# Transposing the attention probabilities by DMA in place of TensorE

## The edit

The normalised probabilities go to a buffer of their own (`probs`, fp32, one tile), and are split there into two fp16 parts in SBUF (`split`, also one tile): the high part by ScalarE, the low part by VectorE. SyncE issues two transposing DMAs per tile, from `split` into `PT`, the operand of the product with VW. TensorE's ten transposes and their PSUM banks are gone. The product, and the residual behind it, come one step later, and the passes are high by high, high by low, low by high. VectorE's low split moves from the head of its step to a place behind the scaled maxima. The loads of the first expert weights are issued one per step between the transposes.

```diff
+        early_words = wkv1_early[:].rearrange("p i c s n -> p (i c s n)")
+        probs = early_words[:, 2 * D:2 * D + HKP]
+        split = early_words[:, 2 * D + HKP:2 * D + 2 * HKP].bitcast(F16).rearrange("p (a n) -> p a n", a=2)
...
-            FIRST, LAST = -5 if combine else -4, T + 2
+            FIRST, LAST = -5 if combine else -4, T + 3
...
+            def landed(eng, arrived, t, par, half):
+                if not isinstance(t, int) or t >= 0:
+                    eng.wait_ge(arrived[par], 16 * half + 16)
...
+                    def transpose(t, par):
+                        sp.wait_ge(phi_done, t + 1)
+                        wait(sp, pv_done, t - 1)
+                        sp.dma_start(PT[:, par, 0], split[:, 0], transpose=True).then_inc(hi_in[par], 16)
+                        sp.wait_ge(plo_done, t + 1)
+                        sp.dma_start(PT[:, par, 1], split[:, 1], transpose=True).then_inc(lo_in[par], 16)
+                    for t in range(T):
+                        if layer == 0 and t == 0:
+                            for q in range(2):
+                                w1_load(sp, 0, q)
+                        if layer == 0 and t + 2 < N1:
+                            w1_load(sp, (t + 2) // 2, t % 2)
+                        transpose(t, t % 2)
...  VectorE, step s
-                        if ok(s - 2):
-                            t = s - 2
-                            dve.wait_ge(phi_done, t + 1)
-                            nc.vector.scalar_tensor_tensor(
-                                out=PT[:, par, 1].rearrange("p j n -> p (j n)"), in0=pT, scalar=PS,
-                                in1=PT[:, par, 0].rearrange("p j n -> p (j n)"),
-                                op0=ALU.mult, op1=ALU.subtract).then_inc(plo_done, 1)
...
                         if ok(s + 1):
                             for b in range(2):
                                 scaled_maximum(s + 1, odd, b)
+                        if ok(s - 2):
+                            t = s - 2
+                            dve.wait_ge(phi_done, t + 1)
+                            landed(dve, lo_in, t - 1, odd, pair - 1 - odd)
+                            nc.vector.scalar_tensor_tensor(out=split[:, 1], in0=probs, scalar=PS, in1=split[:, 0],
+                                                           op0=ALU.mult, op1=ALU.subtract).then_inc(plo_done, 1)
...  ScalarE, step s
                         if ok(s - 1):
                             t, q = s - 1, 1 - par
-                            act.wait_ge(tp_done, t + 1)
-                            wait(act, pv_done, t - 1)
-                            nc.scalar.activation(PT[:, q, 0].rearrange("p j n -> p (j n)"), pT, ACT.Copy,
-                                                 scale=PS).then_inc(phi_done, 1)
+                            act.wait_ge(nrm_done, t + 1)
+                            wait(act, plo_done, t)
+                            landed(act, hi_in, t - 1, par, pair - 1)
+                            nc.scalar.activation(split[:, 0], probs, ACT.Copy, scale=PS).then_inc(phi_done, 1)
...  GpSimd, step s
                             pool.wait_ge(rec_done, s + 1)
-                            z = S[:, par, 0:HK].rearrange("p (h k) -> p h k", k=SK)
-                            nc.gpsimd.tensor_tensor(z, z, srec[:, par, :].unsqueeze(2).to_broadcast([P, H, SK]),
+                            wait(pool, plo_done, s)
+                            nc.gpsimd.tensor_tensor(probs[:, 0:HK].rearrange("p (h k) -> p h k", k=SK),
+                                                    S[:, par, 0:HK].rearrange("p (h k) -> p h k", k=SK),
+                                                    srec[:, par, :].unsqueeze(2).to_broadcast([P, H, SK]),
                                                     ALU.mult).then_inc(nrm_done, 1)
...  TensorE, step s
-                        if ok(s - 1):
-                            t = s - 1
-                            pe.wait_ge(nrm_done, t + 1)
-                            wait(pe, plo_done, t)
-                            for j in range(J):
-                                last = nc.tensor.transpose(pT[:, j * P:(j + 1) * P], S[:, odd, j * P:(j + 1) * P], ident[:])
-                            last.then_inc(tp_done, 1)
...
-                        if ok(s - 2):
-                            t = s - 2
-                            pe.wait_ge(plo_done, t + 1)
+                        if ok(s - 3):
+                            t = s - 3
+                            landed(pe, hi_in, t, odd, pair - 1 - odd)
                             wait(pe, epi_done, t)
                             n = 0
-                            for pp, pv in ((0, 0), (1, 0), (0, 1)):
+                            for pp, pv in ((0, 0), (0, 1), (1, 0)):
+                                if pp:
+                                    landed(pe, lo_in, t, odd, pair - 1 - odd)
                                 for j in range(J):
-                                    last = nc.tensor.matmul(pO, PT[:, par, pp, j, :], VW[:, pv, b2, j, :],
+                                    last = nc.tensor.matmul(pO, PT[:, odd, pp, j, :], VW[:, pv, b2, j, :],
                                                             start=(n == 0), stop=(n == 3 * J - 1))
```

More of the change, by code:

```diff
@@ L259, in gpsimd @@
                 nc.gpsimd.memset(VB0, 0.0).then_inc(s_c, 1)
-                nc.gpsimd.memset(S[:, :, HK:HKP], 0.0).then_inc(s_c, 1)
+                nc.gpsimd.memset(probs[:, HK:HKP], 0.0).then_inc(s_c, 1)
                 nc.gpsimd.memset(minus_half, -0.5).then_inc(s_c, 1)
@@ L408, in attention @@
             nrm_done = sem(name + "_normalised")
-            tp_done = sem(name + "_p_transposed")
+            hi_in = [sem(name + f"_p_hi_transposed_{q}") for q in range(2)]
+            lo_in = [sem(name + f"_p_lo_transposed_{q}") for q in range(2)]
             phi_done = sem(name + "_p_hi")
@@ L422, in attention @@
             pS = banks[:, 1:4, :]
-            pT = banks[:, 4:7, :].rearrange("p a b -> p (a b)")[:, 0:HKP]
             pO = banks[:, 7, 0:D]
@@ L463, in _ @@
                     sync_before(sp)
-                    if layer == 0:
-                        w1_loads(sp)
-                    else:
+                    if layer != 0:
                         ffn_loads(sp)
+                    def transpose(t, par):
[11 more added lines that the diff above has]
+                        transpose(t, t % 2)
                     sync_after(sp)
@@ L506, in step @@
                                 dve.wait_ge(comb_done, s + 5)
-                        if ok(s - 3):
-                            t = s - 3
+                        if ok(s - 4):
+                            t = s - 4
                             dve.wait_ge(pv_done, t + 1)
@@ L564, in step @@
                         if ok(s):
-                            wait(act, tp_done, s - 1)
+                            wait(act, nrm_done, s - 1)
                             for h in range(H):
@@ L660, in scores, with step @@
                         last.then_inc(sc_done, 1)
-                    def step(s, par, b1, b2):
+                    def step(s, par, pair, b1, b2):
                         odd = 1 - par
@@ L696, in batches @@
                     def batches(s):
-                        return min(max(s + 1, 0), T - 1) // TB, min(max(s - 2, 0), T - 1) // TB
+                        return min(max(s + 1, 0), T - 1) // TB, min(max(s - 3, 0), T - 1) // TB
                     tensor_before(pe)
@@ L710, in _ @@
                                 for k in range(2):
-                                    step(2 * i + (s + k), (s + k) % 2, *batches(s))
+                                    step(2 * i + (s + k), (s + k) % 2, i + (s + k) // 2, *batches(s))
                             s += 2 * n
                         else:
-                            step(s, s % 2, *batches(s))
+                            step(s, s % 2, s // 2, *batches(s))
                             if s in tail:
@@ L818, in flamingo_kernel, with w1_load @@
         s_slot = sem("slot_table")
-        def w1_loads(sp):
+        def w1_load(sp, i, par):
             rows = a["L0_ffn_W1"].rearrange("e (c p) (h n) -> p (e c) h n", p=P, h=2)
[L824 to L836, removed]
+            dst = (raw_last1 if par and isinstance(i, int) and i == N1 // 2 - 1 else
+                   piece_a32[:, bass.ds(2 * i + (par + 1), 1), :].rearrange("p a n -> p (a n)"))
+            wait(sp, s_w1[par], 16 * i)
+            sp.dma_start(dst, rows[:, bass.ds(i, 1), par, :].rearrange("p a n -> p (a n)")).then_inc(s_w1[par], 16)
         def w1_piece(q):
@@ L1487, in vector @@
                         nc.vector.tensor_scalar(ln_gamma, ln_gamma, (1.0 + EPS) ** -0.5, None, ALU.mult).then_inc(s_l1b, 1)
-                nc.vector.memset(S[:, :, HK:HKP], 0.0).then_inc(s_l1b, 1)
+                        nc.vector.memset(probs[:, HK:HKP], 0.0).then_inc(s_l1b, 1)
             def tensor(pe):
@@ L1796, in weights, with first_x @@
```

(2 more changed lines are left out.)

## The program it belongs to

```python
# layer 0; layer 1 has an affine layernorm, and heads of 64
logits = jnp.einsum('bhqd,bhkd->bhqk', qh, k) * scale
attn = jax.nn.softmax(logits, axis=-1)
values = jnp.einsum('bhqk,bhkd->bhqd', attn, v)
out = values @ W_o + b_o
...
x = x + jnp.tanh(g_xattn[0]) * _L0_xattn_ref(_layernorm(x, axis=-1), ctx_1024, ...)
```

## Baseline

| | |
|---|---|
| time, median of 3 | 1287.52 us (1286.69 to 1287.94) |
| the profiled execution: its time, its span | 1288.54 us, 1286.8 us |
| PE, DVE, ACT, POOL busy, share of the span | 88%, 73%, 52%, 45% |
| 120 to 200 us (attention of layer 0): PE, DVE, ACT, POOL busy | 80.00, 79.23, 78.05, 62.42 of 80 us |
| 980 to 1040 us (attention of layer 1): PE, DVE, ACT, POOL busy | 59.73, 59.64, 39.48, 54.66 of 60 us |
| ten transposes of the probabilities in one step, on PE | 1.25 us |

### Its profile

The page is one execution under the profiler, slowest core; times in us unless marked ns, Lnnn a source line. Parts: engine busy times, 40 slices in busy tenths (PEclk is TensorE's granted clock), DMA queues, the critical chain, the costliest instruction groups (busy, mean ns, idle before and its releaser), DMA issues. The chain is left out here.

```text
span 1286.8 us, 29530 instructions
## 1 busy us (share of the span) xinstructions
PE 1136.8 (88%) x8932; PEld 910.2 (71%) x8933; DVE 937.3 (73%) x1836; ACT 668.2 (52%) x1799; POOL 577.0 (45%) x664
## 2 busy tenths in 40 slices
PE   6699999975049999999999999896899999977897
PEld 4478888843039989888988888694677777754443
DVE  4799999887965555555555555265899999976997
ACT  2499999837513323233323333253566666645775
POOL 4677777557611111111111111125899999730100
PEclk9799999978559999999999999998899999989999
DMA  5250000065012211111111112303111111000001
GB/s 169 83 172 10 1 1 1 1 204 189 0 50 87 57 45 49 49 49 49 49 49 45 48 45 48 103 20 67 34 34 34 33 34 34 17 1 1 34 33 66
DMA packets 51178, 67.33 MB, mean 52 GB/s; under 512 B 6708, under 2 KB 41648, under 8 KB 50993
## 3 DMA queue, kind: packets, MB, share of 16 engines
q1 hardware_dynamic: 44209, 47.69, 11.5%
q0 software_dynamic: 6912, 18.88, 5.4%
HBM read 47.95 MB, written 18.61 MB: 52 GB/s over the span
## 5 line engine op out<-in xcount | busy, mean ns | idle before, releaser
L1299 ACT ACTIVATE work<-banks,b_cols 128x256 f32<-128x256 f32 x312 | 131.0, 471 | 300.1 <-PE banks L1237 300.1
L572 ACT ACTIVATE work<-banks,nmax 128x77 f32<-128x77 f32 x1024 | 228.9, 388 | 0.2
L1237 PE MATMUL banks<-work,region_a 128*128 128x256 f16 x1872 | 225.7, 274 | 0.9 <-DVE work L1310 0.9
L691 PE MATMUL banks<-region_b,work 128*128 128x256 f16 x1920 | 222.3, 274 | 3.3 <-DVE x_res L511 3.3
L1252 PE MATMUL banks<-region_b,work 128*128 x1872 | 223.3, 273 | 0.0
L691 PEld LDWEIGHTS banks<-region_b,work 128*128 128x128 f16 x1920 | 188.8, 98 | 26.2 <-DVE work L499 2.9
L1237 PEld LDWEIGHTS banks<-work,region_a 128*128 x1872 | 183.9, 98 | 23.9 <-issue 1.2
L1252 PEld LDWEIGHTS banks<-region_b,work 128*128 128x128 f16 x1872 | 181.5, 98 | 20.3
L1317 DVE CAST work<-work 128x512 f16<-128x512 f32 x156 | 66.2, 424 | 151.7 <-ACT work L1299 151.5
L625 POOL TENSOR_TENSOR work<-work,srec 128x1232 f32<-128x1232 f32 x64 | 143.9, 2248 | 42.5 <-DVE srec L545 42.5
L1203 POOL COPY idx_ring<-slot_token 128x2 int32 (+1 forms) x41 | 7.5, 183 | 334.0 <-PE banks L1226 307.4
(11 more groups left out here) (223 smaller groups left out, 1729.9 us busy)
## 6 DMA issues: line engine op xcount, KB each, us to landing
ys<-work SPq DMA_DIRECT2D x39, 256.0 KB, 2.1
region_a<-in_L_ffn_W SPq DMA_DIRECT2D x31, 256.0 KB, 2.9
region_b<-in_L_ffn_W SPq DMA_DIRECT2D x7, 1024.0 KB, 8.1
x_res<-in_x SPq DMA_DIRECT2D x4, 1024.0 KB, 11.0
xs<-region_b SPq DMA_DIRECT2D x8, 512.0 KB, 3.7
out<-x_res SPq DMA_DIRECT2D x8, 512.0 KB, 2.9
wkv_early<-in_L_xattn_w_kv SPq DMA_DIRECT2D x6, 256.0 KB, 3.4
work<-xs,idx_ring POOLq DMA_INDIRECT x80, 2.8
```

What stands on the lines that cost most here:

```text
L572: nc.scalar.activation(S[:, par, h * SK:(h + 1) * SK], pS[:, b, at:at + SK], ACT.Exp, bias=nmax[:, par, h:h + 1], scale=softmax_scale).the ...
L691: last = nc.tensor.matmul(pO, PT[:, par, pp, j, :], VW[:, pv, b2, j, :], start=(n == 0), stop=(n == 3 * J - 1))
L1237: last = nc.tensor.matmul(banks[:, b, (f % 2) * TT:(f % 2) * TT + TT], wA[:, bass.ds(e, 1), o:o + P].rearrange("p a m -> p (a m)"), xgT[:, ...
L1299: nc.scalar.activation(hf[:, b % 2, k * TT:(k + 1) * TT], banks[:, b, k * TT:(k + 1) * TT], ACT.Gelu, bias=b1f[:, bass.ds(e * FC + (2 * b ...
```

## Measured

Run time went up by 25.1%.

The kernel takes 1611.78 us (median of 4 runs, 1605.72 to 1614.86) where the one before takes 1287.73 us: a ratio of 1.2507, with a 95% interval of 1.2472 to 1.2542. That is 324 us more.

The account below looks back on a forecast made before the run. The prediction took a tile-to-tile loop of waits in both attentions as the bound: 31 turns of 3.8 us more and 31 of 4.2 make 248 us on 1287.5, plus 25 us for clock, forecast 1560 us, range 1490 to 1690.

Parts of the forecast that it names:

- The direction and the mechanism: Whole kernel: slower, chance 0.94, through a loop of waits per tile from the single probabilities buffer and the late low split.
- Layer 0: Attention of layer 0: loop members sum to 8.9 us, about 10.0 with small operations; 31 turns of 3.8 us more.
- the small operations and hand-offs: Layer 0 loop: an estimated 1.1 us per turn on top of the 8.9 us of named members.
- Layer 1: Attention of layer 1: about 12.1 us per turn, 31 turns of 4.2 us more.
- GpSimd's three operations for the next x: Layer 1 loop: the transpose of the next x waits for three operations of 0.72 us behind the normalisation.
- The clock term: TensorE, idle for much of a step, may be granted less clock; its scores are in the loop; 25 us added.
- The transfers: Between tiles: the 10 us there should cover two transfers of 0.33 MB; no row timed a transposing one.
- The other side: Early low split keeps the loop open; lighter TensorE shortens layer 1 some 0.3 us a step, about 1278 us; faster 0.04.

## Afterwards

### Why the prediction was right, and where a term of it was not

**The main cause, as measured.** The change makes the kernel 324 us slower because it closes a loop of waits from tile to tile. The normalised probabilities have one buffer, so GpSimd may not normalise tile t+1 until VectorE has done the low split of tile t; VectorE does that split only behind the maxima of tile t+3; these need scores, and the scores need exponentials that ScalarE starts only behind the high split of tile t, which needs the normalisation of tile t, and that one waited for the low split of tile t-1 in the same way. Ahead of its normalisations GpSimd now idles for 391 us until a low split ends; before the change no such idle time hung on a low split. With the low split moved back to the head of VectorE's step, and nothing else changed, the kernel took 1352.4 us in place of 1611.8: 259 of the 324 us are gone, with all 128 transposing DMAs still in it. That shows what the place of the split costs. That the single buffer is the other half of the cause is read from the program and from GpSimd's waits; no run has two buffers.

**The direction and the mechanism held.** The prediction named this loop and gave its members, all but one in layer 1. A GpSimd multiply of 1.22 us added ahead of the normalisation, where GpSimd idled for over 5 us, made the kernel 89.6 us slower, so the normalisation is a member. The forecast of 1560 us with a range of 1490 to 1690 holds the measured 1611.8, and the chance of slower was put at 0.94.

**Layer 0 was sized right in its sum, by two terms that offset each other.** The prediction took 2.7 us for twelve exponentials, 0.6 for the scores, 0.6 for a maximum, 1.5, 2.25 and 1.24 for low split, normalisation and high split, and 1.1 for the rest: 10.0 us per turn, 3.8 us more than before, 118 us in all. The trace has 10.0 us per turn and 118.7 us in all. But in a turn of 10.24 us that I read through, the scores stood for 1.43 us, from the end of the twelfth exponential to the start of the second maximum, and the small operations and hand-offs for about 0.5 us, in place of 0.6 and 1.1. That the two cancelled is luck.

**Layer 1 was undersized.** The prediction had a turn of 12.1 us, and 31 turns of 4.2 us more, or 130 us. Measured were 14.9 us per turn and 207 us more. (The terms that it names for this layer add up to 11.6 us; it does not say what the other 0.5 is.) It rightly put GpSimd's three operations for the next x behind the normalisation and into the loop, since TensorE's transpose of x waits for them. But then it went on by ScalarE, with the exponentials. TensorE's own program order is the longer way: behind the transpose of x stands the product with the values of another tile, 30 matmuls that took 4.7 and 5.8 us in two turns next to each other, and only then the scores of the first two banks. In the turn of 14.86 us, 7.1 us lie between the start of that product and the second maximum, where the prediction had 3.95 us for twelve exponentials and one bank of scores. With the product put ahead of the transpose of x, layer 1 took 42 us less (13.5 us per turn) and the kernel 1566.6 us. The rows of the kernel before already pointed there: TensorE was busy for 59.7 of 60 us in this attention, and between 980 and 1000 us this product made up 16.4% of the chain of work that ended last.

**The clock term was too small, and for layer 1 in the wrong place.** The prediction allowed 25 us for a lower granted clock, in the scores. In layer 0 that is where it fell: the six matmuls of the second bank took 1.33 us in place of 0.76, with the clock at 0.50 (the 1.2 GHz level) in that stretch; TensorE had idled for 3.4 us ahead of the scores. In layer 1 it fell on the product. Before the change, with the granted clock of that attention at 0.96, its 32 products took 112.2 us; after it, with TensorE idle for 6.5 us ahead of each transpose of x, the granted clock there is 0.78, and they took 164.5 us. That is 52 us more in a member of the loop. The lower clock is a consequence of the loop and not a rival to it: with the loop opened, the granted clock in layer 1 was 0.97 and 0.94 in two stretches of 60 us, and most products took 3.44 us again, as before the change.

**The transfers were off the path, as forecast.** The prediction had no row for a transposing DMA and held that the 10 us between tiles would cover two. They land 3.4 us after the issue. With plain copies in their place, which leave the probabilities untransposed and land in 2.4 us, the kernel took 1614.3 us, no less.

**The other side.** The prediction's strongest way to a faster kernel was that the low split comes early, which opens the loop, and gave 1278 us for it. The premise was then built, and its price was 1352.4 us. The lighter TensorE brought nothing, since VectorE and GpSimd had been full as well. That this forecast was 74 us too low is a miss of its own: it left out what the split from SBUF does to VectorE and GpSimd (next section but one), and with plain copies in addition it was still 1347.0 us. Of the 64 us above the kernel before, 24.9 are in the attention of layer 0 and 31.5 in that of layer 1. In twelve turns of layer 0, where VectorE is busy without a break, its subtract-and-multiply took 11.9 us in place of 5.0 and its scaling of the maxima 9.2 in place of 3.8, together 1.0 us per turn, and the turn grew by 0.9. In twelve turns of layer 1 GpSimd's gather issues took 35.6 us in place of 25.5, which is 0.8 of the 1.1 us by which a turn grew. So those stalls are about the size of what stays; no run takes them away, so that they set it is read from the traces and not shown.

### What to carry to other kernels

When a buffer goes from two to one, write down the new wait as an edge from tile to tile, and follow it through the program order of every engine until it comes back; the sum along that cycle is a floor for the step, however idle the engines are. (Here that edge was read from the program; the experiments moved and lengthened other members of the cycle.) The place of an instruction within an in-order step can decide it: here moving one block of six lines was worth 259 us. And when following the cycle, take at each engine all that stands ahead in its order, as the product on TensorE did, and not only the instruction that has the data dependence.

### What the hardware showed that I had not expected

**VectorE and GpSimd get in each other's way in SBUF, and the new order makes them meet.** With the low split at the head of VectorE's step, layer 0 has this in its timeline:

```profile
181.39 2.25 POOL L644 TENSOR_TENSOR wkv_early<-work,srec 128x1232 f32<-128x1232 f32 x1 [2.20 <-DVE wkv_early L520]
...
183.07 0.67 DVE L503 TENSOR_SCALAR nmax<-smax 128x6 f32<-128x6 f32 x2
...
185.07 1.15 POOL L860 TENSOR_TENSOR region_a<-region_a  x1
...
185.39 0.98 DVE L557 TENSOR_SCALAR work<-x_res,mv,rstd 128x256 f32 x1
```

VectorE's subtract-and-multiply (L557), 0.40 us in the kernel before (median 402 ns of 64), began while a GpSimd multiply ran, and took 0.98 us: it ended at 186.37, 0.15 us behind the multiply's end at 186.22. The same holds for 26 of its 64 executions in this kernel: each ended 0.15 us behind that multiply. In the kernel before it also met the multiply, but near its end (154.08, with the multiply ending at 154.32), and lost next to nothing. In the kernel as changed it fell upon the normalisation or the multiply by gamma instead, and its median is 812 ns. The two small scalings of the maxima (L503), 0.21 us together in layer 0 of the kernel before, took 0.67 us here: they ended at 183.74, 0.10 us behind the normalisation's end at 183.64. It also goes the other way. In the same kernel with the low split first, in layer 1:

```profile
1054.67 1.47 DVE L520 SCALAR_TENSOR_TENSOR wkv_early<-wkv_early 128x1280 f16<-128x1280 f32 x1
1054.76 2.21 POOL L620 DMA_INDIRECT work<-ys,idx_now  x1 [0.30 <-issue]
```

A gather issue of GpSimd, at most 1.21 us in the kernel before, takes 2.21 us when it begins 0.09 us behind the start of the low split, which now reads both its inputs from SBUF where one came from PSUM. In this kernel 20 of the 64 gather issues overlapped a low split by over 0.5 us, and 17 of these took 1.37 to 2.22 us; the other 44 took at most 1.23 us. The Trainium skill, "SBUF — State Buffer", section "Who interferes with whom", has VectorE's second port pair as the only one of GpSimd: a VectorE operation in a two-port mode, or one with two SBUF inputs against a GpSimd operation that reads SBUF, contends for it, the pair is an exclusive lock, and the one that comes second is blocked for the whole instruction. The rows of layer 0 agree with that (0.98 us in place of 0.40, ending just behind the multiply); whether VectorE's operation was in a two-port mode is in no trace. In the rows of layer 1 the gather's extra time is 1.0 us or somewhat more, less than the split's 1.47, so it does not wait for all of it in addition; and whether a gather issue reads SBUF in that time is in no trace either.

**A transposing DMA within SBUF costs 1.0 us more than a plain one here.** The same 0.33 MB land in 3.4 us with the transpose and in 2.4 without it (2.5 with the low split first). The issue of a transposing one takes about 1.33 us of SyncE's queue, where that of an expert-weight load took 0.68. With the low split first, where a turn of layer 0 is 7.0 us and has two of them, the DMA engines were busy for 0.64 of their time in layer 0 with transposes and for 0.38 with plain copies.
